# Loads reordered, two projections ahead of the first scores, and matmuls on a zeroed tile, in a three-part decoder layer

## What was changed

The identity, the first two tiles of x and the first halves of Q and K are loaded first, the mask behind the first half of K, and the other six tiles of x after the weights of the output projection. The setup transposes two tiles of x and the first halves of Q and K, makes two projections (y0, y1), and then transposes the second halves. Projections y2 and y3, the transposes of V (s-v0, s-v1) and those of the other six tiles of x (s-x0, s-x1) become items of the first batch's steps, whose list is laid out anew. Ten bf16 matmuls of 128x128 by 128x512 on a zeroed tile, whose results nobody reads, stand in three places of the setup. Q's landing place moves to another buffer.

```diff
+        idle = sb("idle", [P, 512], BF16)
...
-        BEFORE = ["next-y0", "next-y1", "next-y2", "next-y3"]
-        STEP_FIRST = {t: [n for n in STEP_ITEMS.get(t, []) if n not in OF_LAST] for t in range(H)}
-        for t, name in ((0, "s-rows"), (2, "s-xw"), (5, "s-o0"), (6, "s-o1"), (11, "s-mask0"), (12, "s-mask1")):
-            STEP_FIRST[t].append(name)
+        BEFORE = ["next-y0", "next-y1"]
+        STEP_FIRST = {0: ["y2", "y3"], 1: ["s-v0", "s-xw"], 2: ["s-v1"], 3: ["v0"], 4: ["v2", "ctx"], 5: ["y4", "s-rows"],
+                      6: ["y5", "k0", "k1"], 7: ["s-o0"], 8: ["cv", "s-o1"], 9: ["y6", "s-x0"], 10: ["y7", "s-x1"],
+                      11: ["v1", "s-mask0"], 12: ["v3", "s-mask1"], 13: STEP_ITEMS[13], 14: STEP_ITEMS[14]}
...
+            sp.dma_start(x_n[:, 0:QT, :], xv[:, 0:QT, :]).then_inc(ld_x, 16)
             for n in range(2):
-                sp.dma_start(q_raw[:, 4 * n:4 * n + 4, :], half(aQ, n)).then_inc(ld_qk[n], 16)
-            sp.dma_start(x_n[:, 0:4, :], xv[:, 0:4, :]).then_inc(ld_x, 16)
-            sp.dma_start(x_n[:, 4:8, :], xv[:, 4:8, :]).then_inc(ld_x, 16)
-            sp.dma_start(mask_raw[:, :, :], mask.rearrange("a b (t p) k -> p (a b t) k", p=P)).then_inc(ld_mask, 16)
+                sp.dma_start(q_raw[:, 4 * n:4 * n + 4, :], half(aQ, n)).then_inc(ld_q[n], 16)
+            sp.dma_start(causal[:, :], c_causal).then_inc(ld_ca, 16)
             sp.dma_start(v_raw, aV.rearrange("(j two) h m -> (two h) j m", two=2)).then_inc(ld_v, 16)
-            sp.dma_start(causal[:, :], c_causal).then_inc(ld_ca, 16)
             for n, w in enumerate((Wq, Wk, Wv, Wo)):
                 sp.dma_start(xw_raw[:, n, :], w).then_inc(ld_xw, 16)
             sp.dma_start(ctx_n[:, :, :], ctx_in[0].rearrange("(t p) m -> p t m", p=P)).then_inc(ld_ctx, 16)
             sp.dma_start(rope[:, :, :], c_rope).then_inc(ld_tab, 16)
             sp.dma_start(o_raw, aO).then_inc(ld_o, 16)
+            sp.dma_start(x_n[:, QT:, :], xv[:, QT:, :]).then_inc(ld_xr, 16)
...
+            pool.memset(idle[:, :], 0.0).then_inc(idle_ready, 1)
...
-                act.dma_start(k_raw[:, 4 * n:4 * n + 4, :], half(aK, n)).then_inc(ld_qk[n], 16)
             act.dma_start(ident[:, :], c_ident).then_inc(ld_id, 16)
+            act.dma_start(k_raw[:, 0:4, :], half(aK, 0)).then_inc(ld_k[0], 16)
+            act.dma_start(mask_raw[:, :, :], mask.rearrange("a b (t p) k -> p (a b t) k", p=P)).then_inc(ld_mask, 16)
+            act.dma_start(k_raw[:, 4:8, :], half(aK, 1)).then_inc(ld_k[1], 16)
...
-            take(1, qk_T[:, 4:8, :], banks[1].rearrange("p (a c) -> p a c", a=4))
-            take(3, qk_T[:, 12:16, :], banks[3].rearrange("p (a c) -> p a c", a=4))
-            take(5, x_T[:, 512:1024], banks[5])
-            take(7, v_T[:, 512:1024], banks[7])
+            four = lambda v: v.rearrange("p (a c) -> p a c", a=4)
+            act.wait_ge(setup_ready, 3)
+            nc.scalar.activation(qk_T[:, 8:12, :], four(psS[1]), ACT.Copy).then_inc(setup_act, 1)
+            act.wait_ge(setup_ready, 4)
+            nc.scalar.activation(qk_T[:, 4:8, :], four(psT[:, :]), ACT.Copy).then_inc(setup_act, 1)
+            act.wait_ge(setup_ready, 5)
+            nc.scalar.activation(qk_T[:, 12:16, :], four(psZ[:, :]), ACT.Copy).then_inc(setup_act, 1)
...
-            def transposes(n, src):
-                for c in range(4):
-                    last = nc.tensor.transpose(banks[n][:, c * P:(c + 1) * P], src(c), ident[:, :])
+            def transposes(bank, count, src):
+                for c in range(count):
+                    last = nc.tensor.transpose(bank[:, c * P:(c + 1) * P], src(c), ident[:, :])
                 last.then_inc(setup_ready, 1)
 
+            def keep_busy(count):
+                for _ in range(count):
+                    nc.tensor.matmul(psZ[:, :], idle[:, 0:P], idle[:, :], start=True, stop=True)
+
+            pe.wait_ge(idle_ready, 1)
+            keep_busy(5)
             pe.wait_ge(ld_id, 16)
-            for n in range(4):
-                pe.wait_ge(ld_qk[n % 2], 32)
-                transposes(n, lambda c: (q_raw, k_raw)[n // 2][:, 4 * (n % 2) + c, :])
-            pe.wait_ge(ld_x, 32)
-            for n in range(4, 6):
-                transposes(n, lambda c: x_n[:, 4 * (n - 4) + c, :])
-            pe.wait_ge(ld_v, 16)
-            for n in range(6, 8):
-                transposes(n, lambda c: v_raw[:, 4 * (n - 6) + c, :])
-
+            pe.wait_ge(ld_x, 16)
+            transposes(psS[2], QT, lambda c: x_n[:, c, :])
+            keep_busy(2)
+            pe.wait_ge(ld_q[0], 16)
+            transposes(psS[0], 4, lambda c: q_raw[:, c, :])
+            pe.wait_ge(ld_k[0], 16)
+            transposes(psS[1], 4, lambda c: k_raw[:, c, :])
+            keep_busy(3)
+            pe.wait_ge(setup_dve, 2)
+            pe.wait_ge(setup_act, 1)
+            y_proj(pe, 0, 0, ps[0])
+            y_proj(pe, 0, 1, ps[1])
             pe.wait_ge(open_ready, 1)
-            pe.wait_ge(setup_dve, 2)
-            nc.tensor.matmul(banks[2][0:1, 0:1], open_row[:, 1:2], open_row[:, 1:2], start=True,
+            nc.tensor.matmul(psS[2][0:1, 0:1], open_row[:, 1:2], open_row[:, 1:2], start=True,
                              stop=True).then_inc(open_summed, 1)
 
-            pe.wait_ge(setup_act, 4)
-            pe.wait_ge(setup_dve, 4)
+            pe.wait_ge(ld_q[1], 16)
+            transposes(psT, 4, lambda c: q_raw[:, 4 + c, :])
+            pe.wait_ge(ld_k[1], 16)
+            transposes(psZ, 4, lambda c: k_raw[:, 4 + c, :])
             pe.wait_ge(flag_ready, 1)
             pe.sem_inc(pv_ready, 8)
             pe.sem_inc(prob_T_ready, 4)
-            y_proj(pe, 0, 0, ps[0])
-            y_proj(pe, 0, 1, ps[1])
-            pe.wait_ge(proj_dve, 1)
-            y_proj(pe, 0, 2, ps[0])
-            pe.wait_ge(proj_dve, 2)
-            y_proj(pe, 0, 3, ps[1])
...
+                elif name in ("s-v0", "s-v1"):
+                    pe.wait_ge(ld_v, 16)
+                    turn_four(bank, lambda c: v_raw[:, 4 * int(name[-1]) + c, :])
+                elif name == "s-x0":
+                    pe.wait_ge(ld_xr, 16)
+                    turn_four(bank, lambda c: x_n[:, QT + c, :])
+                elif name == "s-x1":
+                    for c in range(2):
+                        last = nc.tensor.transpose(bank[:, c * P:(c + 1) * P], x_n[:, QT + 4 + c, :], ident[:, :])
...
-                    pe.wait_ge(proj_dve, h // 2 + 2)
+                    pe.wait_ge(proj_dve, pl.emptied("y3") if h else 2)
...
-            take(0, qk_T[:, 0:4, :], banks[0].rearrange("p (a c) -> p a c", a=4))
-            take(2, qk_T[:, 8:12, :], banks[2].rearrange("p (a c) -> p a c", a=4))
+            dve.wait_ge(setup_ready, 1)
+            nc.vector.tensor_copy(x_T[:, 0:S], psS[2][:, 0:S]).then_inc(setup_dve, 1)
+            dve.wait_ge(setup_ready, 2)
+            nc.vector.tensor_copy(qk_T[:, 0:4, :], psS[0].rearrange("p (a c) -> p a c", a=4)).then_inc(setup_dve, 1)
 
             dve.wait_ge(ld_mask, 16)
             nc.vector.tensor_scalar(maskb[:, :, :], mask_raw[:, :, :], NEG_MASK, None, ALU.mult).then_inc(maskb_ready, 1)
@@ -886,26 +912,16 @@
             nc.vector.tensor_reduce(open_row[:, 0:1], maskb[:, :, 0:(KT - 1) * P], AX.XY, ALU.max).then_inc(open_max, 1)
             dve.wait_ge(open_max, 1)
             nc.vector.tensor_scalar(open_row[:, 1:2], open_row[:, 0:1], -1.0, None, ALU.is_ge).then_inc(open_ready, 1)
-            take(4, x_T[:, 0:512], banks[4])
-            take(6, v_T[:, 0:512], banks[6])
+
             dve.wait_ge(open_summed, 1)
-            nc.vector.tensor_copy(early_open[:, :], banks[2][0:1, 0:1]).then_inc(flag_ready, 1)
-
-            dve.wait_ge(ld_rows, 80)
-            pair = lambda v: v.rearrange("p (i two) -> p i two", two=2)
-            for i in range(2):
-                nc.vector.tensor_copy(pair(rows_s[:, :])[:, :, i], pair(rows[0:2, :])[:, :, 1 - i]).then_inc(rows_s_ready, 1)
+            nc.vector.tensor_copy(early_open[:, :], psS[2][0:1, 0:1]).then_inc(flag_ready, 1)
+            take_y(dve, 0, 1, ps[0])
+            take_y(dve, 1, 2, ps[1])
+            copy_xb(0)
```

More of the change, by code:

```diff
@@ L346, in self_attention @@
         rinv = sb("rinv", [P, 4, 2])
-        q_raw = y_T[:, 0:4, :].rearrange("p a b -> p (a b)").rearrange("p (j d) -> p j d", j=8)
+        q_raw = z_T[:, 4:8, :].rearrange("p a b -> p (a b)").rearrange("p (j d) -> p j d", j=8)
         k_raw = z_T[:, 0:4, :].rearrange("p a b -> p (a b)").rearrange("p (j d) -> p j d", j=8)
@@ L352, in self_attention @@
         xw_raw = prob_T[:, 0:4, 0:D]
-        ld_x = sem("ld_x"); ld_qk = [sem(f"ld_qk{n}") for n in range(2)]; ld_v = sem("ld_v"); ld_o = sem("ld_o")
+        ld_x = sem("ld_x"); ld_xr = sem("ld_xr"); ld_q = [sem(f"ld_q{n}") for n in range(2)]; ld_k = [sem(f"ld_k{n}") for n in range(2)]; ld_v = sem("ld_v"); ld_o = sem("ld_o")
         ld_id = sem("ld_id"); ld_ca = sem("ld_ca"); ld_xw = sem("ld_xw"); ld_rows = sem("ld_rows")
```

(66 more changed lines are left out.)

## The program it belongs to

```python
# x: (4, 256, 128); Q, K, V: (16 heads, 64, 128); O: (128, 1024)
q = einsum('nhm,btm->bnth', Q, x); k = einsum('nhm,btm->bnth', K, x); v = einsum('nhm,btm->bnth', V, x)
attn = softmax(where(causal, einsum('bnqh,bnkh->bnqk', q, k), -1e10))
z = einsum('bnqk,bnkh->bnqh', attn, v)
x = layernorm(x + einsum('ma,bqa->bqm', O, z))
x = layernorm(x + cross_attention(x, ctx, mask))   # 16 heads of 8, rotary positions, 512 context rows
x = layernorm(x + moe(x))                          # 8 experts of 256, the best 2 of each token
```

## The kernel as it stood

| | us |
|---|---|
| median of 3 runs (310.55 to 312.28) | 311.83 |
| the profiled execution's own time | 311.6 |
| its span in the trace | 309.8 |
| TensorE matmuls busy | 272.5 (88% of the span) |
| VectorE busy | 173.5 (56%) |
| ScalarE busy | 162.0 (52%) |
| GpSimd busy | 89.6 (29%) |

### One profiled run, no edit

How to read it: one execution, slowest core, us unless ns; L and a number is a source line. 1 busy time by engine, 2 the same in 40 slices (tenths; PEclk the granted TensorE clock), 3 DMA queues, 4 the chain that set the end, 5 groups by cost and what they waited for, 6 DMA issues and landing times.

```text
span 309.8 us, 6956 instructions
## 1 busy us (share of the span) xinstructions
PE 272.5 (88%) x2200; PEld 203.2 (66%) x2200; DVE 173.5 (56%) x731; ACT 162.0 (52%) x456; POOL 89.6 (29%) x198
## 2 busy tenths in 40 slices
PE   0888899999999999999999886999995999999990
PEld 0865667687777868778677763665561486667790
DVE  0566546566684766845688682556563451332255
ACT  1336677857767776776771133255655513344410
POOL 1013444535444454434551201032344000000012
PEclk9999999999999999999999999799998897999998
DMA  7910110001003010121003106600000000000002
GB/s 221 315 25 12 31 23 0 11 15 33 8 30 85 17 34 0 55 49 39 15 1 88 21 0 180 200 5 0 3 3 0 0 0 2 1 0 0 2 4 75
DMA packets 23372, 12.42 MB, mean 40 GB/s; under 512 B 7362, under 2 KB 23077, under 8 KB 23333
## 3 DMA queue, kind: packets, MB, share of 16 engines
q1 hardware_dynamic: 22082, 11.38, 13.7%
q10 hardware_dynamic: 1254, 0.60, 0.7%
HBM read 10.18 MB, written 1.70 MB: 38 GB/s over the span
## 4 chain that ended last, share of the span: by engine, by line
PE 69%; DVE 13%; issue 6%; DMA 4%; POOL 2%; ACT 2%; DVEq 1%; SPq 0%; ACTq 0%; POOLq 0%
PE pd L1207 8%; PE ps L702 6%; PE px L1197 5%; PE ps L709 5%; PE ps L1197 4%; PE px L810 4%; PE ps L238 4%; PE pd L798 4%; PE pd L796 3%; PE px L829 2%; PE pd L1622 2%; PE px L1638 2%; PE pd L1623 2%; DVE nmaxx L300 2%; PE px L833 2%
## 5 line engine op out<-in xcount | busy, mean ns | idle before, releaser
L550 POOL TENSOR_TENSOR prob<-prob,rinv 128x128 f32<-128x128 f32 x64 | 25.9, 404 | 94.7 <-DVE rinv L933 94.4
L552 POOL TENSOR_TENSOR prob<-prob,rinv 128x256 f32<-128x256 f32 x64 | 39.5, 616 | 0.0
L926 DVE CUSTOM_DVE_ANT_0 prob<-pd,causal 128x128 f32<-128x128 f32 x64 | 18.3, 286 | 34.9 <-PE pd L798 16.7
L702 PE MATMUL ps<-early,big 128*128 (+1 forms) x128 | 31.3, 386 | 2.6 <-ACT ctx_T L636 1.6
L1540 ACT ACTIVATE early<-pd 128x1024 f32<-128x1024 f32 x16 | 16.4, 1024 | 30.4 <-PE pd L1623 30.4
L608 ACT ACTIVATE prob<-prob,nmax 128x256 f32<-128x256 f32 x64 | 31.9, 498 | 0.0
L1312 DVE SCALAR_TENSOR_TENSOR k_op<-pd,comb,k_op 128x128 f32<-128x128 f32 x48 | 13.5, 344 | 28.6 <-PE pd L1207 28.6
L606 ACT ACTIVATE prob<-prob,nmax 128x128 f32<-128x128 f32 x64 | 25.3, 395 | 6.8 <-DVE nmax L928 6.8
L615 ACT ACTIVATE prob_T<-px 128x384 f32<-128x384 f32 x32 | 15.7, 489 | 25.2 <-PE px L810 25.1
L1207 PEld LDWEIGHTS pd<-k_op 128*128 128x128 f32 x224 | 26.3, 192 | 3.5 <-issue 3.0
L300 DVE TENSOR_REDUCE nmaxx<-ps 128x4 f32<-128x512 f32 x32 | 20.9, 685 | 13.2 <-PE ps L291 12.4
(11 more groups left out here) (222 smaller groups left out, 604.5 us busy)
## 6 DMA issues: line engine op xcount, KB each, us to landing
q_op<-q_parts_d SPq DMA_DIRECT2D x12, 192.0 KB
big<-in_L_ffn_w SPq DMA_DIRECT2D x4, 512.0 KB, 6.5
k_op<-k_parts_d SPq DMA_DIRECT2D x36, 32.0 KB
q_parts_d<-q_parts SPq DMA_DIRECT2D x4, 192.0 KB, 2.0
z_T<-in_L_attn_K ACTq DMA_DIRECT2D x2, 256.0 KB, 4.3
early<-in_L_attn_Q SPq DMA_DIRECT2D x2, 256.0 KB, 4.2
x_n<-in_x SPq DMA_DIRECT2D x2, 256.0 KB, 6.0
big<-in_L_attn_V SPq DMA_DIRECT2D x1, 512.0 KB, 7.2
```

The lines of the kernel that those rows point to most:

```text
L550: nc.gpsimd.tensor_tensor(prob[:, s, 0:P], prob[:, s, 0:P], rinv[:, s, 0:1].broadcast_to((P, P)), ALU.mult)
L552: nc.gpsimd.tensor_tensor(prob[:, s, P:3 * P], prob[:, s, P:3 * P], rinv[:, s, 1:2].broadcast_to((P, S)), ALU.mult).then_inc(prob_ready, 1)
L702: last = nc.tensor.matmul(bank[:, i * S:(i + 1) * S], qk_T[:, 8 * i + j, :], x_T[:, bass.ds(b * S, S)], start=True, stop=True)
```

## Measured

Change in run time: -1.3%.

The changed kernel took 306.53 us (median of 20 runs, 303.75 to 308.67), the kernel before 310.61 us (20 runs, 307.29 to 313.55): a ratio of 0.9867, with a 95% interval of 0.9839 to 0.9894, or about 4.1 us. The profiled execution took 306.81 us with a span of 305.0 us, 4.8 us under the span before.

The account below looks back on a forecast made before the run. TensorE was taken to bound the kernel where the change acts: 5.5 us earlier first scores, less 4.3 us moved work, plus 1.5 us idle filled, gives 2.7, rounded to 3 us; forecast 308.8 us, range 306.2 to 311.4.

Parts of the forecast that it names:

- the worth of the unread matmuls: In the setup: they fill waits, cost under 0.5 us and may quicken early transposes, for which 2.7 us was rounded to 3.
- the gain at the first scores: End of the setup: first scores at an estimated 12.5 to 13.5 us instead of 18.68, 5 to 6 us earlier.
- The mechanism: In the setup: the unread matmuls may quicken the early transposes, eight of which took 1.97 us before.
- the two projections at 1.94 us: Ahead of the first scores: two projections instead of four, 1.94 us where all four took 3.88 us.
- the transposes until 7.5 us: In the setup: the first Q and K transposes start near 6 us and end near 7.5 us, an estimate.
- their copying out: In the setup behind the Q and K transposes: a step towards the first scores, given no size of its own.
- the mask's flag: Ahead of the first scores: the flag as a step on the way to them, given no size.
- two copies of 0.69 us: Ahead of the first scores: two copies of 0.69 us counted among the last steps to them.
- What is given back: First sixteen steps: two projections and transposes of V and x move in, 4.3 us more TensorE work.
- 1.5 us of it: First sixteen steps: moved work fills some 1.5 us of about 3.6 us idle TensorE, as some waits stay.
- The shift reaches the end: Later batches: TensorE runs over 94% busy there, so the shift should reach the kernel's end.
- The rival, a growing wait for the two PSUM banks: First heads: moved work's copies queue for two PSUM banks, idle grows 3 us, end near 313.5 us; slower given 0.11.

## Looking back

### Why the direction was right and the gain too small

**The main cause.** TensorE bounds the stretch behind the first scores, the first products of queries and keys (in the changed kernel it is busy for 45.88 us of the 49.55 us from there to the first output projection, line 238). Two things set when the first scores start: the order in which the loads land, and the slow pace of TensorE's first matmuls. The first scores came 7.52 us earlier (18.68 to 11.16 us), and 2.87 us was given back behind them, which leaves 4.65 us at the start of that output projection (65.36 to 60.71 us). With only the old order of the loads put back, 4.36 us of that is gone; with only the ten unread matmuls on the zeroed tile taken out, 2.65 us is gone. With both undone, the shorter setup and the new list of steps alone bring the first scores 2.06 us earlier, give back 2.87 us, and make the kernel 0.82 us later than before at the same point (whole time: ratio 1.0057, 1.0022 to 1.0091). So, with the shorter setup in place, the new loads and the unread matmuls made the gain, 1.54 us of it only together; the work moved out of the setup made none by itself. Whether they need the shorter setup is not shown: no run has both of them with all the work left in the setup. That they may is suggested by two runs of the kernel before, in which parts of them gained little at that point: the identity's load put first 0.39 us, since the second four transposes then waited for the second half of K, and 22 unread matmuls ahead of the first transposes 0.95 us. In the changed kernel the two are worth 5.47 us together.

**The step that failed: the worth of the unread matmuls, and with it the gain at the first scores.** The prediction gave the unread matmuls a cost of under 0.5 us and a gain rounded to 0.3 us. Taken out of the changed kernel, they cost 2.65 us: the eight transposes of Q and K go from 1.09 to 1.97 us and the two projections from 1.97 to 3.63 us. The mechanism (they may quicken the early transposes) was seen, its size missed, and its reach to the projections not seen. The price was in the trace before: its first eight transposes took 1.97 us, and only the last eight of the setup were quicker, as its timeline shows:

```profile
12.48 1.40 PE L668 MATMUL px<-ident,big 128*128 128x128 f32 x8
```

The prediction's 5.5 us at the first scores (12.5 to 13.5 us, 5 to 6 us earlier) came as 7.52 us. Without the unread matmuls it would have been 4.88 us, with 2.00 us left at the output projection.

**How the sum hid it.** The prediction took the two projections at 1.94 us, their full pace, which the trace before showed only after 7 us of nearly steady work; without the unread matmuls that term would have been 3.63 us. Its steps were the transposes until 7.5 us, their copying out, the projections, the mask's flag and two copies of 0.69 us; with an estimated 0.7 us for the copying out (one more copy of 0.69 us) and 0.1 to 0.2 us for the flag, which it did not price, they add up to about 11.7 us. The rest up to 12.5 to 13.5 us was slack that no row showed. By luck it covered a part of what the slow pace costs: the range lies between the 11.16 us with the unread matmuls and the 13.80 us without them. The measured steps: transposes from 5.58 to 6.67 (0.8 us sooner than 7.5), projections from 7.45 to 9.42, copies done by 10.92, scores at 11.16 us.

**What is given back: the size right, its reason not.** The prediction moved 4.3 us of TensorE work behind the first scores and let 1.5 us of it fill idle time, 2.8 us net. Measured: 4.59 us more busy, 1.72 us less idle, 2.87 us net. The same stretch, from the first scores to the first output projection, took 49.55 or 49.56 us in the four kernels with the new list (as changed, with the old loads, without the unread matmuls, without both), wherever its start lay, and 46.65 to 46.68 us in three with the old list. But the 1.5 us was an estimate that no row gave, resting on waits that stay, such as 0.86 us behind the key rotation; that wait is gone in the changed kernel, where the same transposes of the rotated keys (line 723) start at 26.8 us without one, and others came in its place (0.64 us at 22.34 us, 0.56 us at 26.16 us). With two of the moved projections, y2 and y3, put back ahead of the first scores, the end of the stretch moved by only 0.07 us, and 1.57 of the 1.72 us stood idle again: the projections filled it, the moved transposes hardly any.

**The shift reaches the end: right.** Between the first output projection and the fourth one the two kernels take 103.33 and 103.31 us.

**The rival, a growing wait for the two PSUM banks: did not come.** Idle TensorE in the stretch fell from 5.39 to 3.67 us, where the rival had it grow by 3 us.

**The sum.** 5.5 - 4.3 + 1.5 = 2.7, rounded up to 3, against 7.52 - 4.59 + 1.72 = 4.65. The forecast of 308.8 us was set against a first median of 311.83 us; over 20 runs the kernel before took 310.61 us. Of the 2.3 us between 308.8 and the measured 306.53 us, 1.2 us lie in that median and 1.1 us in the gain.

### What to carry to other kernels

In a kernel whose main stretch keeps its engine busy, moving work out of the setup gains only the idle time that it fills later (here 1.72 of 4.59 us). Loads in the order of first use, and an engine already at its full pace when they land, were worth as much behind that stretch as at the first scores (2.64 us there and 2.65 us at the output projection for the unread matmuls, 4.36 and 4.36 us for the loads). Here each gained more with the other: early data met a slow engine (2.00 us of gain without the unread matmuls), and unread matmuls ahead of late data had lost most of their effect on the first transposes and stood in the way of others. When such a sum is made, take each step at the pace that the engine will have there, and put no slack in that no row shows.

### What the runs showed of the hardware

- TensorE's first matmuls ran at half pace until it had been busy for a while, and nearly so again after a wait of 4.31 us (eight transposes in 1.78 us). The first five unread matmuls of 512 columns start 0.43 us apart (from 1.3 to 3.0 us), that is 1.2 columns a ns or the lower level of 1.2 GHz; the later three take 0.81 us together, the first 0.38 and each behind it adding about 0.22 us, near the level of 2.4 GHz. Without them eight projection matmuls took 3.63 us where they take 1.97 us. The Trainium skill, page "TensorE: Matmul & The Clock Gate", Part 1, says that the clock is at half rate by default and that activity releases it; the paces agree. The granted clock of these stretches does not show it: it reads 1.00 from 5.58 to 13.80 us of the kernel without unread matmuls too, so at the start of a program the duration of like instructions is what to read.
- Matmuls on a tile of zeros did for this as well as real ones: behind 22 of them, eight transposes took 1.04 us from the first on, against 1.97 us with nothing ahead of them and 1.10 us behind real matmuls.
- A 64 KB load landed 2.3 us after its issue as the first of its queue and 5.4 us behind two of 256 KB; yet moving it alone to the front of the queue gained 0.39 us at the first output projection, since the second half of K then landed only at 7.82 us.
